# Image transfers and the second output layer of a Fourier tokenizer, and one sixth of a difference attention on ScalarE

## The edit

- Layer 0: the three row-shifted copies of a block's images are laid out as one array of 54 rows of 8 KB in DRAM, and one transfer takes the place of three; TensorE reads the samples from it with a stride.
- Second output layer: the first layer's results of four blocks are kept (x4), and four products with 32 columns each (one of them per sample used) go to the four column tiles of the bank. ScalarE evicts that bank once for four blocks. The tokens of a group go to DRAM in one store, and eight loads bring them into H.
- Fourth attention: set 2 of the six sets of keys is formed by ScalarE as relu(q - k), with one activation for each of its 16 keys and the negated k as bias; the other five stay on VectorE.
- TensorE's order at a block's end: second output, first output, mixing, transform along the height. The mixing step has an argument for parts, but all of it is done at the last one.

```diff
--- before.py
+++ after.py
@@ -188,11 +188,12 @@
         lines = dram("lines_scratch", [2, 128, 4, 512])
+        tokens = dram("tokens_scratch", [NG, 2, 128, 512])
...
         conv_0, lift_t, w0 = sb("conv_0", [32, 9, 32]), sb("lift_t", [32, 9, 54]), sb("w0", [54, 32])
-        q1_w, q1_b, q2_w, q2_b = sb("q1_w", [128, 128]), sb("q1_b", [128, 1]), sb("q2_w", [128, 4]), sb("q2_b", [36, 1])
+        q1_w, q1_b, q2_w, q2_b = sb("q1_w", [128, 128]), sb("q1_b", [128, 1]), sb("q2_w", [128, 32]), sb("q2_b", [128, 1])
         dft_w, dft_h = sb("dft_w", [128, 64]), sb("dft_h", [128, 32])
...
@@ -209,7 +210,9 @@
         flat = lambda x: x.rearrange("p a b -> p (a b)")
-        hout = [flat(fall[32 * u:32 * u + 4, 0:32, :]) for u in range(2)]
+        img0 = img[0:54].rearrange("p u s h w -> p u (s h w)")
+        x4 = flat(fall[:, 0:16, :]).rearrange("p (j x) -> p j x", j=4)
+        hout = flat(fall[:, 16:32, :]).rearrange("p (g u x) -> p g u x", g=2, u=2)
         tiles = [anew[:], zt[:].rearrange("p a b c -> p (a b c)")]
...
@@ -263,11 +266,11 @@
                         sp.wait_ge(stored[k], 16 * (m - NG + 1))
-                for dy in range(3):
-                    rows = slice(8 * b + dy, 8 * b + dy + 8)
-                    if l == 0:
-                        sp.dma_start(img[18 * dy:18 * dy + 18, B % RING], d["x18"][g, :, :, rows, :]).then_inc(img_in[B % RING], 16)
-                    else:
+                if l == 0:
+                    sp.dma_start(img0[:, B % RING], d["x54"][g, :, b]).then_inc(img_in[B % RING], 48)
+                else:
+                    for dy in range(3):
+                        rows = slice(8 * b + dy, 8 * b + dy + 8)
                         sp.dma_start(img[32 * dy:32 * dy + 32, B % RING],
...
@@ -315,6 +318,14 @@
                 sp.dma_start(d2[:, m % 2], mixed[4 * g:4 * g + 4].rearrange("s o k m -> (s o) (k m)")).then_inc(d2_in[m % 2], 16)
+
+            def load_tokens(g):
+                sp.wait_ge(tok_out[g % 2], 16 * (g // 2 + 1))
+                for u in range(2):
+                    for j in range(4):
+                        h = 32 * u + 8 * j
+                        sp.dma_start(H[h:h + 8, 4 * g:4 * g + 4, :],
+                                     tokens[g, u, 32 * j:32 * j + 4, :].rearrange("s (h w) -> h s w", w=64)).then_inc(h_in, 16)
...
@@ -357,9 +368,12 @@
                         load_d2(m + 2)
+                    if b == 3 and m >= FORWARD + 2:
+                        load_tokens(m - FORWARD - 2)
+            for g in range(NG - 2, NG):
+                load_tokens(g)
             sp.wait_ge(txt_in, 16)
-            for u in range(2):
-                sp.wait_ge(h_in[u], 64 * NG // 2)
+            sp.wait_ge(h_in, 128 * NG)
...
@@ -395,10 +409,8 @@
             def hand_over(g):
-                pool.wait_ge(q2_ready, NB * (g + 1))
-                for s in range(4):
-                    pool.dma_start(H[0:64, 4 * g + s, :],
-                                   hout[g % 2][s:s + 1, :].rearrange("p (h w) -> p h w", w=64)).then_inc(h_in[g % 2], 16)
+                pool.wait_ge(q2_ready, 2 * (g + 1))
+                pool.dma_start(tokens[g].rearrange("u p x -> p u x"), hout[:, g % 2]).then_inc(tok_out[g % 2], 16)
...
@@ -464,21 +476,22 @@
-            def mix(l, u, q, banks, names):
-                if q == 0:
+            def mix(l, u, q, banks, names, part=None):
+                if q == 0 and not part:
                     pe.wait_ge(mode_in[u], 32 * NG * (l + 1))
...
                         pe.wait_ge(w_neg, 8 * (l + 1))
-                for mh in range(2):
+                for mh in range(0 if part else 2):
                     take(names[mh], mix_kept[mh], 16 * l + 8 * u + q + 1)
-                for j in range(16):
+                for j in range(16) if part is None else range(4 * part, 4 * part + 4):
                     for mh in range(2):
...
                                        start=True, stop=True, skip_group_check=True)
-                mm.then_inc(mix_done, 1)
+                if part in (None, 3):
+                    mm.then_inc(mix_done, 1)
...
@@ -514,7 +527,8 @@
                     for s in range(4):
-                        pe.matmul(pa[B % 2][32 * s:32 * s + 32, :], w0[:], img[0:54, B % RING, s], start=True, stop=False,
+                        pe.matmul(pa[B % 2][32 * s:32 * s + 32, :], w0[:], img0[:, B % RING].rearrange("p (h s w) -> p h s w", s=4, w=64)[:, :, s, :],
+                              start=True, stop=False,
                                   skip_group_check=True)
...
@@ -538,12 +552,12 @@
-            def second_out(i):
-                take("pw", q2_ready, i + 1)
-                pe.wait_ge(q1_leaky, i + 1)
-                p0 = 32 * (i // NB % 2)
-                pe.matmul(pw[p0:p0 + 4, :], q2_w[:], xt[:, i % 2], start=True, stop=True, skip_group_check=True
-                          ).then_inc(q2_done, 1)
+            def second_out(Q):
+                take("pw", q2_ready, Q + 1)
+                pe.wait_ge(q1_leaky, 4 * Q + 4)
+                for j in range(4):
+                    mm = pe.matmul(pw[32 * j:32 * j + 32, :], q2_w[:], x4[:, j], start=True, stop=True, skip_group_check=True)
+                mm.then_inc(q2_done, 1)
...
@@ -572,8 +586,16 @@
                 for b in range(NB):
-                    B = NB * m + b
+                    B, i = NB * m + b, NB * (m - FORWARD) + b
+
+                    def mix_part(part):
+                        if b >= 4 and mixing(m):
+                            l, u, q = mixing(m)
+                            if part == 3:
+                                mix(l, u, q + b - 4, pz, ("pz0", "pz1"))
+
                     taps(B)
+                    mix_part(0)
                     if m + 1 < GROUPS:
...
@@ -585,25 +607,22 @@
                         along_w(n, b // 2 - 1)
+                    mix_part(1)
                     inverse_w(B)
+                    mix_part(2)
                     if b >= 1 and m < FORWARD:
...
                         turn_pixels(n - 1, NB - 1)
+                    if i >= 5 and i % 4 == 1:
+                        second_out(i // 4 - 1)
+                    if i >= 1:
+                        first_out(i - 1)
+                    mix_part(3)
                     if b == 7 and 1 <= m <= FORWARD:
                         along_h(n - 1)
-                    if b >= 4 and mixing(m):
-                        l, u, q = mixing(m)
-                        mix(l, u, q + b - 4, pz, ("pz0", "pz1"))
-                    i = B - NB * FORWARD
-                    if i >= 1:
-                        first_out(i - 1)
-                    if i >= 2:
-                        second_out(i - 2)
-            i = NB * NG - 1
-            first_out(i)
-            second_out(i - 1)
-            second_out(i)
+            first_out(NB * NG - 1)
+            second_out(2 * NG - 1)
...
@@ -640,20 +659,18 @@
                 act.wait_ge(q1_done, i + 1)
-                if i >= 2:
-                    act.wait_ge(q2_done, i - 1)
-                act.activation(xt[:, i % 2], pb[0][:], ACT.Identity, bias=q1_b[:]).then_inc(q1_ready, 1)
-
-            def keep_second(i):
-                g, b = i // NB, i % NB
-                act.wait_ge(q2_done, i + 1)
                 if i == 0:
                     act.wait_ge(mixed_out[0], 64 * LAYERS)
-                if b == 0 and g >= 2:
-                    act.wait_ge(h_in[g % 2], 64 * (g // 2))
-                p0 = 32 * (g % 2)
-                act.activation(hout[g % 2][:, 512 * b:512 * b + 512], pw[p0:p0 + 4, :], ACT.Identity, bias=q2_b[p0:p0 + 4]
-                               ).then_inc(q2_ready, 1)
+                if i >= 4:
+                    act.wait_ge(q2_done, i // 4)
+                act.activation(x4[:, i % 4], pb[0][:], ACT.Identity, bias=q1_b[:]).then_inc(q1_ready, 1)
+
+            def keep_second(Q):
+                g = Q // 2
+                act.wait_ge(q2_done, Q + 1)
+                if Q % 2 == 0 and g >= 2:
+                    act.wait_ge(tok_out[g % 2], 16 * (g // 2))
+                act.activation(hout[:, g % 2, Q % 2], pw[:], ACT.Identity, bias=q2_b[:]).then_inc(q2_ready, 1)
...
@@ -2030,7 +2045,7 @@
-DIFF_OWNERS = "DDDDDD"
+DIFF_OWNERS = "DDADDD"
...
@@ -2204,14 +2218,22 @@
                     act.wait_ge(half_done, 2 * HALVES * (m - 2))
+                act.activation(nk[:, m % 3].rearrange("p j t -> p (j t)"), F[1][:, 2 * T:4 * T], ACT.Copy, scale=-1.0)
                 act.activation(qk[:, m % 3].rearrange("p k j t -> p (k j t)"), F[1][:, 0:4 * T], ACT.Copy
...
-            def positive(i, x):
-                now = far[:, i % 2, share["S"][x]]
-                act.wait_ge(apart_ready, len(share["S"]) * i + x + 1)
-                act.activation(now, now, ACT.Relu).then_inc(far_ready["S"], 1)
+            def apart(i):
+                for h in share["A"]:
+                    free_half(act, i, h)
+                    for k in range(KEYS):
+                        key = KEYS * h + k
```

(62 more changed lines are left out.)

## The computation

```python
h = concatenate([grid, x], -1) @ P_w + P_b          # 2 + 3 channels -> 32
for i in range(4):
    h_ft = rfft2(h)
    w_c = spec_wr[i] + 1j * spec_wi[i]
    modes = einsum('bixy,ioxy->boxy', h_ft[:, :, :16, :16], w_c)
    h = leaky(irfft2(modes, s=(64, 64)) + conv3x3(h, conv_w[i]) + conv_b[i])
h = leaky(h @ Q1_w + Q1_b)
out = (h @ Q2_w + Q2_b)[..., 0]                     # one value per pixel
```

```python
diff = Q[:, :, None] - K[:, None, :]
attn = einsum('bqkgd,d->bqkg', relu(diff), w_mlp) + b_mlp
attn = softmax(relu(attn), axis=2)
out = einsum('bqkg,bkdg->bqdg', attn, V)
```

## The kernel as it stood

| what | value |
|---|---|
| median of three runs | 10316.37 us (10301.32 to 10337.9) |
| profiled execution, its time / its span | 10293.25 us / 10291.5 us |
| TensorE busy | 9429.3 us (92%) |
| VectorE busy | 5178.6 us (50%) |
| ScalarE busy | 4379.4 us (43%) |
| mean of all transfers | 110 GB/s |
| 512 KB store of a pair of blocks, median from issue to landing | 7.7 us |
| layer 0, first to last product with the image | 196.0 to 972.8 us |
| layers 1 to 3, first to last tap | 983.1 to 3508.6 us |
| fourth attention, first to last score product | 5824.0 to 6217.0 us |

### Profiler output for the unedited kernel

How to read it: one execution, slowest core, us unless ns; L and a number is a source line. 1 busy time by engine, 2 the same in 40 slices (tenths; PEclk the granted TensorE clock), 3 DMA queues, 4 the chain that set the end, 5 groups by cost and what they waited for, 6 DMA issues and landing times. The chain is left out here.

```text
span 10291.5 us, 170290 instructions
## 1 busy us (share of the span) xinstructions
PE 9429.3 (92%) x62970; PEld 5542.8 (54%) x62970; DVE 5178.6 (50%) x13115; ACT 4379.4 (43%) x8401; POOL 1320.2 (13%) x1748
## 2 busy tenths in 40 slices
PE   6888999999999898767889875999999999999998
PEld 4554555545444364334655563566666666666665
DVE  1222222222333365444322596777777777777764
ACT  2222222222233475434532223555655555555554
POOL 1111111111100123201000021111111111111110
PEclk7888898998999999678975687999999999999998
DMA  6777898898856303111000002444443434443442
GB/s 159 175 183 195 200 252 198 215 231 201 207 129 140 88 2 77 32 29 34 2 4 0 3 2 57 116 112 106 110 108 104 114 104 112 106 114 105 111 107 71
DMA packets 800510, 1136.52 MB, mean 110 GB/s; under 512 B 130308, under 2 KB 556580, under 8 KB 782794
## 3 DMA queue, kind: packets, MB, share of 16 engines
q1 hardware_dynamic: 748906, 955.07, 39.0%
q0 software_dynamic: 50816, 170.95, 4.9%
HBM read 782.48 MB, written 191.10 MB: 95 GB/s over the span
## 5 line engine op out<-in xcount | busy, mean ns | idle before, releaser
L2603 PE MATMUL pk_kv<-pk_wt,pk_table 128*128 128x384 f32 x8192 | 2979.8, 485 | 0.0
L2996 DVE SCALAR_TENSOR_TENSOR pk_wt<-pk_sc,pk_ex 128x768 f32<-128x768 f32 x2048 | 1956.0, 956 | 1093.1 <-ACT pk_ex L2769 1079.4
L2769 ACT ACTIVATE pk_ex<-pk_sc,pk_shift 128x768 f32<-128x768 f32 x2048 | 1835.1, 900 | 1099.6 <-PE pk_sc L2591 1099.6
L2603 PEld LDWEIGHTS pk_kv<-pk_wt,pk_table 128*128 128x128 f32 x8192 | 1493.7, 189 | 686.7 <-issue 0.9
L524 PE MATMUL ft_pa<-ft_img,ft_conv_w 96*32 96x504 f32 (+1 forms) x9216 | 1257.5, 639 | 8.9 <-DMA ft_img<-ft_acts_scratch 8.6
L639 ACT ACTIVATE ft_vtmp<-ft_pa,ft_conv_b 128x512 f32<-128x512 f32 x512 | 352.0, 687 | 1825.5 <-PE ft_pa L531 1825.5
L2591 PE MATMUL pk_sc<-pk_stack,pk_sel 96*128 96x384 bf16 x4096 | 1008.5, 327 | 1.4 <-DVE pk_wt L2996 1.3
L755 DVE SCALAR_TENSOR_TENSOR ft_anew<-ft_vtmp 128x512 f32<-128x512 f32 x512 | 355.5, 694 | 830.5 <-ACT ft_vtmp L639 763.8
L2591 PEld LDWEIGHTS pk_sc<-pk_stack,pk_sel 96*128 96x128 bf16 x4096 | 376.4, 99 | 577.1 <-issue 313.8
L524 PEld LDWEIGHTS ft_pa<-ft_img,ft_conv_w 96*32 96x32 f32 x9216 | 304.9, 114 | 625.8 <-issue 618.8
L531 PE MATMUL ft_pa<-ft_inv_w,ft_zt 128*128 128x256 f32 x2048 | 605.1, 421 | 0.0
(11 more groups left out here) (472 smaller groups left out, 13217.5 us busy)
## 6 DMA issues: line engine op xcount, KB each, us to landing
ft_img<-ft_acts_scratch SPq DMA_DIRECT2D x1152, 256.0 KB
pk_table<-in_pk_table_dram SPq DMA_DIRECT2D x128, 2048.0 KB, 9.0
pk_stack<-pk_piece SPq DMA_DIRECT2D x3072, 48.0 KB, 2.2
ft_acts_scratch<-ft_anew POOLq DMA_DIRECT2D x192, 512.0 KB, 7.7
ft_img<-in_x_dram SPq DMA_DIRECT2D x384, 144.0 KB
ft_lines_scratch<-ft_y POOLq DMA_DIRECT2D x200, 256.0 KB, 7.2
ft_y<-ft_lines_scratch SPq DMA_DIRECT2D x400, 128.0 KB, 7.4
f_share<-f_share_scratch SPq DMA_DIRECT2D x32, 768.0 KB, 8.1
```

The costliest lines, as they stand in the source:

```text
L2603: mm = pe.matmul(KV[u][:, 0:TG], table[:, u, 2 * c + k, :], wt[:, g % 3, k, :], start=(c == 0 and k == 0), stop=(c == STEPS - 1 and k == 1))
L2769: act.activation(ex[:, g % 2], SC[g % 2][:, :, 0:TG], ACT.Exp, bias=shift[:]).then_inc(ex_ready, 1)
L2996: dve.scalar_tensor_tensor(wt[:, g % 3], SC[g % 2][:, :, 0:TG], 0.0, ex[:, g % 2], ALU.is_ge, ALU.mult).then_inc(wt_ready, 1)
```

## Expected

It took TensorE to bound the tokenizer's last layer, VectorE the difference attention, and image waits to hold up layer 0; 90 - 8 + 48 + 70 = 200 us from 10316 gave 10116 us, between 10030 and 10200.

## Measured

Change in run time: -1.2%.

The changed kernel takes 10190.40 us (median of four runs, 10172.62 to 10211.84); the kernel before, run beside it, took 10308.85 us. The ratio is 0.9881, 95% interval 0.9853 to 0.9910: 118 us or 1.2% faster. The profiled execution, the shortest of the four, took 10172.62 us; its span is 10170.8 us.

The account below looks back on a forecast made before the run.

Parts of the forecast that it names:

- Layer 0's single transfer: In layer 0: one image transfer spares the queue two issues a block; half the 105 us wait and some clock, 70 us less.
- Second output layer: In the tokenizer's last layer: 130.7 us of TensorE time becomes about 41 us for 32 sets, about 90 us less.
- Mixing steps: In TensorE's order at a block's end: they only change place, so nothing gained or lost.
- Attention: In the difference attention: one in six of VectorE's halves goes to ScalarE, 56 us less there, counted as 48 us.
- The tokens' way through DRAM: After the last block: one store and one load in place of one store, 8 us more.

## Afterwards

### Why the prediction held, and where its terms did not

The forecast was 200 us less, 10116 us, within 10030 to 10200; 10190 us was measured, 118 us less. Direction and range were right, the sum was not: one term was forecast as zero and costs about 40 to 50 us, one that is worth 71 us was not seen at all, and two were too large. That the time lies in the range is luck: without those unforeseen 71 us it would be about 10261 us, above the range.

The main cause of the faster kernel is a set of gains, of which the largest was no part of its stated work, against one loss. Each part was taken alone against the kernel before, or as the difference of two such runs: buffer addresses -71 us, second output layer beyond them -46 (117 in all, less 71), attention -44, image transfer -13, place of the mixing steps +53. They add up to -121 us. Two of these terms depend on the rest. Between kernels that have the moved buffers the image transfer gives nothing: the new output layer alone takes 10196 us, with the attention and the transfer added 10152 us, and the 44 us between them are the attention's. Of these 10152 us the new place of the mixing steps makes the changed kernel's 10190, a loss of 38 us and not 53.

- **Addresses (not foreseen).** The weights of the second output layer grew from 4 to 32 columns, and by the layout of the program, which rounds buffer sizes up to a multiple of 32 bytes, that moved all later buffers of the tokenizer by 96 bytes a partition: the image ring from byte 40352, 160 above a multiple of 256, to 40448, a multiple of it. An unused buffer of 96 bytes in the kernel before took 71 us off it. The loads of the lines landed after 6.7 us for 8.0, and layer 0, in which TensorE waits for such transfers, went from 787 to 748 us. The Trainium skill, page "DMA: Bandwidth & Descriptors", section "How a descriptor splits into AXI transactions", says that a transaction must start at a 256-byte boundary, so that for a descriptor that starts off one the bytes from the boundary below are fetched as well, unused, and still cost beats (steps of 32 bytes); the trace agrees as far as the loads of lines land after 6.7 us for 8.0 from the moved addresses. Only these two offsets were tried, and whether 256 or a smaller step is what counts is open.
- **Layer 0's single transfer (forecast: 70 us less).** Alone it gave 13 us. The forecast took off half of the waits for images, 105 us, and some clock, because the queue is spared two issues a block. But TensorE still waited 101 us for images with the single transfer alone, and 74 us with that unused buffer alone and three transfers. With the buffers moved and the mixing steps in their old place, layer 0 takes 742.5 us with three transfers and 742.3 us with one. Between these two kernels the issue got cheaper (three of 0.76 us a block against one of 0.29), but other transfers land later: the block stores after 8.5 us for 7.0, the loads of lines after 7.4 for 6.6. In the changed kernel layer 0 did lose 32 us and start 11 us earlier; that is the work of the addresses.
- **Second output layer (forecast: 90 us less).** It gave 46 us beyond the addresses; layer 3 went from 791 to 742 us. The forecast counted its whole busy time, 1.02 us a block, as time on the path, and 1.29 us for each set of four in its place. The trace before shows that its product filled only one column tile and ran in part beside the taps of the next block. The timeline of TensorE in layer 3 before (start, length, line, records):

```profile
3117.62 0.59 PE L545 MATMUL ft_pw<-ft_xt,ft_q_w 128*4 128x512 f32 x1
3117.63 0.64 PE L524 MATMUL ft_pa<-ft_img,ft_conv_w 96*32 96x512 f32 x3
3118.05 0.59 PE L545 MATMUL ft_pw<-ft_xt,ft_q_w 128*4 128x512 f32 x1
3118.08 3.11 PE L524 MATMUL ft_pa<-ft_img,ft_conv_w 96*32 96x512 f32 x21
```

  The two passes of the second product start at the same times as taps (3 and 21 records); the next block's second product starts at 3123.43 us, so a block takes 5.81 us. After, a block without the product takes 5.00 us (3112.32 to 3117.32), one with the set of four 6.19 us (to 3123.51):

```profile
3112.32 2.76 PE L538 MATMUL ft_pa<-ft_img,ft_conv_w 96*32 96x512 f32 x24
...
3117.32 2.76 PE L538 MATMUL ft_pa<-ft_img,ft_conv_w 96*32 96x512 f32 x24
...
3121.45 1.06 PE L559 MATMUL ft_pw<-ft_fall,ft_q_w 128*32 128x512 f32 x8
3122.45 1.12 PE L552 MATMUL ft_pb<-ft_anew,ft_q_w 128*128 128x512 f32 x2
3123.51 2.76 PE L538 MATMUL ft_pa<-ft_img,ft_conv_w 96*32 96x512 f32 x24
```

  So the layer cost 0.81 us a block, the set 1.19 us for four: 0.51 us a block or 65 us for 128 at full clock. The rest fits the clock: layer 3 ran at 1.00 throughout before, at 0.97 with the new output layer alone, and by an estimate from these two figures, 742.5 us times the missing 0.03, that is 22 us. The clock falls behind the mixing steps there although they were not moved; that it is the missing second products that let it fall is argued from this and was not tried by itself.
- **Mixing steps (forecast: nothing).** "Only change place" was the step that failed. The new place alone costs 53 us, and putting the steps back in the changed kernel gives 38 us, 10152 for 10190 us. A mixing step is 32 products of 32 columns, and in it the granted clock falls, mostly, to the lower of its two levels, 1.2 GHz, and stays there for some microseconds. What stands there pays. In layers 0 to 2 that is the transform along the height at the new place: 7.04 us for 3.66 where the fall hits it in full. In layer 3 it is the taps, which follow the mixing step at once at the new place: with the place alone changed the layer took 811.4 us for 789.5, at a clock of 0.97 for 1.00. In the changed kernel the transform's mean is 302 ns a record against 277 with the steps put back, 211.5 against 180.4 us busy. These 31 us are not all lost: layers 0 to 2 differ by 18.9 us between the two profiled executions, the taps there being a little faster (651 and 662 ns a record for 659 and 668), and layer 3 by 7.8 us. Most of the step from 53 to 38 us lies in layer 3, 21.9 us against 7.8: with the new output layer the clock there is below 1.00 with the steps in either place (0.98 in the old, 0.96 in the new).

  The mixing step itself loses nothing at the lower clock. Ahead of layer 0 the kernel before runs eight of them without a gap, 4.28 to 4.29 us each; the windows of the first three (start and end, length, busy time of PE, PEld, DVE, ACT and POOL, granted clock, share of the transfers, GB/s) show the clock fall from 1.00 through 0.72 to 0.50, where it stays for the other five:

```profile
130.36:134.47 4.11, 4.11 (x65) 4.11 (x66) 0.69 (x1) 0.60 (x1) 0.54 (x1) 1.00 0.82 250
134.47:138.56 4.09, 4.09 (x69) 4.09 (x68) 1.02 (x1) 1.02 (x1) 0.54 (x1) 0.72 0.64 197
138.56:142.65 4.09, 4.09 (x69) 4.09 (x68) 1.02 (x1) 1.02 (x1) 0.00 (x0) 0.50 0.31 87
```

  The fall does not come behind every such step, nor behind mixing steps alone. In the last layer of the kernel before, with the two output products of 512 columns behind each step, the clock stayed at 1.00 (four steps lie in the first window below). The transform along the height, short products too, was followed by taps of 4.45 us with no mixing step near it (second window, clock 0.61):

```profile
2875.00:2950.00 75.00, 75.00 (x660) 42.32 (x658) 22.49 (x30) 24.92 (x35) 3.83 (x8) 1.00 0.51 110
...
2716.10:2720.48 4.38, 4.38 (x25) 0.92 (x25) 0.69 (x1) 0.00 (x0) 1.95 (x5) 0.61 0.88 289
```

  The Trainium skill, page "TensorE: Matmul & The Clock Gate", Part 1, has the slow clock as the default that activity releases; the trace agrees only in part: TensorE did not idle around these steps and its clock fell all the same.
- **Attention (forecast: 48 us less).** 44 us alone, and 49 us in the stretch of the changed kernel: right, by the mechanism named, VectorE bounding the stage and giving one of its six sets to ScalarE. ScalarE's activation took 0.377 us and not 0.33; it is busy for 235 of the stretch's 344 us, VectorE for 330.
- **The tokens' way through DRAM (forecast: 8 us more).** From the last second product to the first score product of the fourth attention it is 2316 us after and 2309 before. The direction fits, but kernels without this part differ by more in that stretch (2323 us with the image transfer alone), so it is not shown.

Left open: the 76 us that TensorE still waits in layer 0 of the changed kernel, in 18 waits over 16 groups. The queue waits there for stores of lines ahead of its image loads (40.5 us in 14 waits from 184 to 990 us). Whether that is the cause is not shown; moving those loads was not tried.

### What to carry to other kernels

When a change alters the size of any buffer, look where the buffers behind it come to lie: here 96 bytes were worth more than each of the three parts that were meant. Taking away a product that fills one column tile need not give back its busy time (here 0.81 us a block for 1.02); measure the period of the block with and without it. And order matters on an engine that is never idle: look at what stands behind a stretch of short products. Here the mixing steps lost nothing behind the transform, and the transform lost up to 3.4 us behind a mixing step.

### What the runs showed of the hardware

- With SBUF addresses at a multiple of 256 bytes, and not 160 above one, the same transfers landed 9 to 20% earlier in four groups of them (loads of lines 6.7 for 8.0 us, stores of blocks 6.9 for 7.6 us), and the whole kernel took 0.7% less. Other offsets were not tried.
- The granted clock falls while TensorE is busy without a gap: in 32 mixing products (64 by 64 weights, 32 columns, 4.3 us in all) it fell from 1.00 to a mean of 0.81, and the taps behind took 5.3 us for 2.76 at 0.51. Where products of 512 columns stood behind each such step, in the last layer of the kernel before, it stayed at 1.00.
- Those mixing products took 4.28 to 4.30 us at a granted clock of 1.00 and of 0.50 alike, while the 16 products of 32 columns of the transform along the height, with 128 by 128 weights, went from 3.66 to 7.04 us.
